# Two-layer cross-attention in one planned program: the norm of layer 0 cut into steps that either ACT or DVE may take

## The diff under test

`yy` keeps only the addition out of the bank, and the squares become a step of their own, `sq`, which ACT or DVE may take. On ACT it is the function Square with a sum as second output. Its unused result goes into `AO` in place of `ynT`, so `yy` no longer waits for the `W1` of the group before, and the next group's `o1`, which writes `AO`, waits for `sq`. The addition of 1e-6 moves from DVE into `yyp` on POOL, as an instruction of its own ahead of the power. `hhi` and `xn` may be taken by ACT or DVE. For `xn` on ACT (Identity with scale and bias) POOL's `rstdp` gets a second instruction, `nb` = -mu * rstd; `mu` is stored negated. All numbers that place the steps are new (about 400 of them; two lines are shown), and so is the order on every engine.

```diff
-WIN = (-45.9, 19.0)
+WIN = (-46.7, 19.8)
-LATE = (-2.5, -10.5, 3.25, -7.75, 3.5, 16, 8.5, -4.75)
+LATE = (-2.5, -13, -5, -14.75, -7, 1.75, 11, 9.5)
...
-        add("hhi", g, on=A, at=at(), after=[("lh", g) if g else ("h0",)] + (
+        add("hhi", g, on=A + P, at=at(), after=[("lh", g) if g else ("h0",)] + (
...
-            add("o1", g, c, on=A, at=at(), after=[("o0", g, c), ("xol", g - 1) if g else None],
+            add("o1", g, c, on=A, at=at(), after=[("o0", g, c), ("sq", g - 1) if g else None],
...
-        add("yy", g, on=A, at=at(), after=[("O", g), ("xop", g)] + ([("W1", g - 1, c) for c in range(4)] if g else []),
+        add("yy", g, on=A, at=at(), after=[("O", g), ("xop", g)],
             empties=(("O", g), "other"))
-        add("yyp", g, on=G, at=at(), after=[("yy", g)])
+        add("sq", g, on=P + A, at=at(), after=[("yy", g)])
+        add("yyp", g, on=G, at=at(), after=[("sq", g)])
...
-        add("xn", p, on=A, at=at, after=[("rstdp", p)] + (
+        add("xn", p, on=A + P, at=at, after=[("rstdp", p)] + (
...
 # DVE
-                    t = own(e.tensor_tensor(yy[:, :, :], bank[place["O", g]][:, :].rearrange("p (u n) -> p u n", u=2),
-                                            xo[:, :, :], ALU.add))
-                    w.wait_ge(dve_own, t)
+                    e.tensor_tensor(yy[:, :, :], bank[place["O", g]][:, :].rearrange("p (u n) -> p u n", u=2),
+                                    xo[:, :, :], ALU.add).then_inc(dve_steps, 1)
+                elif name == "sq":
+                    g, = key
+                    w.wait_ge(*done("yy", g))
                     for u in range(2):
-                        t = own(e.tensor_tensor_reduce(ynT[0][:, u, :], yy[:, u, :], yy[:, u, :], 1.0 / 256, 0.0,
-                                                       ALU.mult, ALU.add, ss[:, u:u + 1]))
-                    w.wait_ge(dve_own, t)
-                    e.tensor_scalar(rr[:, :], ss[:, :], 1e-6, None, ALU.add).then_inc(dve_steps, 1)
+                        t = e.tensor_tensor_reduce(AO[:, u, :, :].rearrange("p b t -> p (b t)"), yy[:, u, :],
+                                                       yy[:, u, :], 1.0 / 256, 0.0, ALU.mult, ALU.add, ss[:, u:u + 1])
+                    t.then_inc(dve_steps, 1)
...
 # ACT
+                elif name == "sq":
+                    g, = key
+                    w.wait_ge(*done("yy", g))
+                    for u in range(2):
+                        t = e.activation(AO[:, u, :, :].rearrange("p b t -> p (b t)"), yy[:, u, :], ACT.Square,
+                                         scale=0.0625, accum_out=ss[:, u:u + 1])
+                    t.then_inc(act_steps, 1)
...
+                    e.activation(xnrm[p % 2][:, :], X1[p % 4][:, :], ACT.Identity, bias=nb[:, 0:1],
+                                 scale=rstd[:, 0:1]).then_inc(act_steps, 1)
...
 # POOL
-                    w.wait_ge(*done("yy", g))
-                    e.tensor_tensor(rr[:, :], rr[:, :], sm("mh"), ALU.pow).then_inc(pool_steps, 1)
+                    w.wait_ge(*done("sq", g))
+                    e.tensor_scalar(ss[:, :], ss[:, :], 1e-6, None, ALU.add).then_inc(pool_own, 1)
+                    own[0] += 1
+                    w.wait_ge(pool_own, own[0])
+                    e.tensor_tensor(rr[:, :], ss[:, :], sm("mh"), ALU.pow).then_inc(pool_steps, 1)
...
-                    e.tensor_tensor(rstd[:, :], rstd[:, :], sm("mh")[:, 0:1], ALU.pow).then_inc(pool_steps, 1)
+                    e.tensor_tensor(rstd[:, :], rstd[:, :], sm("mh")[:, 0:1], ALU.pow).then_inc(pool_own, 1)
+                    own[0] += 1
+                    w.wait_ge(pool_own, own[0])
+                    e.tensor_tensor(nb[:, :], mu[:, :], rstd[:, :], ALU.mult).then_inc(pool_steps, 1)
```

More of the change, by code:

```diff
@@ L25 @@
 TABLE, LOAD = dict(gelu="gelu", E="exp", sexp="exp"), 1290
-WIN = (-45.9, 19.0)
-HEADAT = -126
-PREP = 15
-LATE = (-2.5, -10.5, 3.25, -7.75, 3.5, 16, 8.5, -4.75)
-STAY = dict(full=0.3, rows=0, grid=2, cols=2, rows32=0.3, cols32=0.3)
-PREFER = (0, 1)
+WIN = (-46.7, 19.8)
+HEADAT = -935
+PREP = 16
+LATE = (-2.5, -13, -5, -14.75, -7, 1.75, 11, 9.5)
+STAY = dict(full=2, rows=0.6, grid=0, cols=4, rows32=0.3, cols32=0)
+PREFER = (0, 2)
 QUOTA = dict(S=6, Z=4, other=6)
-KEEP = 4
+KEEP = 32
 SPARE = 0
@@ L122 @@
     "yea": (482, 590), "gelu": (1824, 1920), ("W1e", "ACT"): (745, 860), ("W1e", "DVE"): (600, 685), "E": (970, 1070), "U": (1150, 1235), ("qe", "ACT"): (745, 860), ("qe", "DVE"): (604, 690),
-    "hhi": (900, 980), ("hlo", "DVE"): (1550, 1630), ("hlo", "POOL"): (2500, 2550), "mk": (210, 290), ("whi", "ACT"): (530, 640), ("whi", "DVE"): (400, 480), ("wlo", "DVE"): (620, 700), ("wlo", "POOL"): (1240, 1290),
+    ("hhi", "DVE"): (900, 980), ("hhi", "ACT"): (970, 1090), ("hlo", "DVE"): (1550, 1630), ("hlo", "POOL"): (2500, 2550), "mk": (210, 290), ("whi", "ACT"): (530, 640), ("whi", "DVE"): (400, 480), ("wlo", "DVE"): (620, 700), ("wlo", "POOL"): (1240, 1290),
     ("Qe", "DVE"): (802, 890), "qs": (400, 500), "smax": (608, 692), "sn": (85, 169),
@@ L126 @@
     ("w2h", "ACT"): (530, 640), ("w2h", "DVE"): (400, 480), ("w2l", "DVE"): (620, 700), ("w2l", "POOL"): (1240, 1290), "Me": (601, 683), "WSe": (600, 680), "uue": (250, 330), "Mg": (400, 480), ("xo", "DVE"): (400, 480), ("xo", "ACT"): (500, 620), ("xol", "DVE"): (900, 980), ("xol", "POOL"): (1200, 1240),
[2 rows of a table removed]
[2 rows of a table added]
     "X": (590, 672), "N": (72, 150), "fin": (400, 480), ("Np", "DVE"): (610, 694),
     ("snp", "POOL"): (1015, 1060), "xop": (2260, 2310),
-    "yyp": (707, 720), "gsp": (1240, 1280), "rstdp": (502, 541), ("Np", "POOL"): (1020, 1070),
+    ("sq", "ACT"): (900, 1020), ("sq", "DVE"): (1150, 1240), "yyp": (1000, 1040), "gsp": (1240, 1280), "rstdp": (800, 840), ("Np", "POOL"): (1020, 1070),
 }
@@ L997, in _ @@
                     w.wait_ge(*done("o0", g, c))
+                    if g:
+                        w.wait_ge(*done("sq", g - 1))
                     e.scalar_tensor_tensor(AO[:, :, 2 * c:2 * c + 2, :],
@@ L1034, in _ @@
                     w.wait_ge(*done("xop", g))
-                    if g:
-                        w.wait_ge(*last([("W1", g - 1, c) for c in range(4)]))
-                    t = own(e.tensor_tensor(yy[:, :, :], bank[place["O", g]][:, :].rearrange("p (u n) -> p u n", u=2),
-                                            xo[:, :, :], ALU.add))
-                    w.wait_ge(dve_own, t)
+                    e.tensor_tensor(yy[:, :, :], bank[place["O", g]][:, :].rearrange("p (u n) -> p u n", u=2),
[3 more added lines that the diff above has]
+                    w.wait_ge(*done("yy", g))
                     for u in range(2):
-                        t = own(e.tensor_tensor_reduce(ynT[0][:, u, :], yy[:, u, :], yy[:, u, :], 1.0 / 256, 0.0,
-                                                       ALU.mult, ALU.add, ss[:, u:u + 1]))
-                    w.wait_ge(dve_own, t)
-                    e.tensor_scalar(rr[:, :], ss[:, :], 1e-6, None, ALU.add).then_inc(dve_steps, 1)
+                        t = e.tensor_tensor_reduce(AO[:, u, :, :].rearrange("p b t -> p (b t)"), yy[:, u, :],
+                                                       yy[:, u, :], 1.0 / 256, 0.0, ALU.mult, ALU.add, ss[:, u:u + 1])
+                    t.then_inc(dve_steps, 1)
                 elif name == "yed":
@@ L1078, in _ @@
                     w.wait_ge(*done("X1", p // 2))
+                    if p and runs["xn", p - 1] == "ACT":
+                        w.wait_ge(*done("xn", p - 1))
                     t = own(e.bn_stats(st6[:, :], X1[p % 4][:, :]))
@@ L1085, in _ @@
                     t = own(e.tensor_scalar(dd[:, :], bank[place["avg", p]][:, 0:1], mv[:, 0:1], None, ALU.subtract))
-                    e.tensor_copy(mu[:, :], bank[place["avg", p]][:, 0:1])
+                    e.tensor_scalar(mu[:, :], bank[place["avg", p]][:, 0:1], -1.0, None, ALU.mult)
                     w.wait_ge(dve_own, t)
@@ L1100, in _ @@
                         w.wait_ge(*done("wlo", 3))
-                    e.tensor_scalar(xnrm[p % 2][:, :], X1[p % 4][:, :], mu[:, 0:1], rstd[:, 0:1], ALU.subtract,
+                    e.tensor_scalar(xnrm[p % 2][:, :], X1[p % 4][:, :], mu[:, 0:1], rstd[:, 0:1], ALU.add,
                                     ALU.mult).then_inc(dve_steps, 1)
@@ L1223, in _ @@
                     e.copy(aos[0][:, :, :, :], AO[:, :, :, :]).then_inc(act_steps, 1)
+                elif name == "sq":
[5 more added lines that the diff above has]
+                    t.then_inc(act_steps, 1)
+                elif name == "hhi":
+                    g, = key
+                    w.wait_ge(d_h, 16 * (g + 1))
+                    if g:
+                        w.wait_ge(*last([("K", g - 1, 0), ("K", g - 1, 1), ("Q", g - 1), ("V", g - 1, 0),
+                                         ("V", g - 1, 1)]))
+                    e.copy(hh[0][:, :, :, :], hraw[:, :, :, :]).then_inc(act_steps, 1)
+                elif name == "xn":
+                    p, = key
```

(9 more changed lines are left out.)

3 lines of the change are left out of this document (2 added, 1 removed), and 140 rows, old and new, of tables (COST, SHIFT).

## What the kernel has to compute

```python
# layer 0 (latents x, context ctx; 16 heads of 16)
h  = concatenate([ctx, x], axis=1)
q  = x @ q_w + q_b;  k, v = split(h @ kv_w + kv_b)
a  = softmax(where(mask, q @ k.T / 16, -inf)) @ v
y  = a @ out_w + out_b + x
yn = y * rsqrt(mean(square(y), axis=-1) + 1e-6) * postnorm_w     # the norm in question
x1 = gelu(yn @ w1 + b1) @ w2 + b2 + x
# layer 1 (input x1 as 64 channels x 256 columns, 8 heads of 64)
mu, var = mean(x1), var(x1)                                      # over a whole batch
xn = (x1 - mu) * rsqrt(var + 1e-5) * gamma + beta                # the second norm in question
out = x1 + Wo @ softmax(q(xn) @ k(ctx) / 8) @ v(ctx) + bo
```

## Baseline

| | us |
|---|---|
| median of the runs | 615.79 |
| time of the profiled execution | 617.08 |
| span of that execution, first to last instruction | 615.3 |
| PE busy | 575.9 |
| DVE busy | 558.1 |
| ACT busy | 494.9 |
| POOL busy | 419.0 |

### Its profile

How to read it: one execution, slowest core, us unless ns; L and a number is a source line. 1 busy time by engine, 2 the same in 40 slices (tenths; PEclk the granted TensorE clock), 3 DMA queues, 4 the chain that set the end, 5 groups by cost and what they waited for, 6 DMA issues and landing times.

```text
span 615.3 us, 20844 instructions
## 1 busy us (share of the span) xinstructions
PE 575.9 (94%) x8436; PEld 466.8 (76%) x8436; DVE 558.1 (91%) x1099; ACT 494.9 (80%) x1863; POOL 419.0 (68%) x399
## 2 busy tenths in 40 slices
PE   5799989899999999999999999999999999998794
PEld 4689867787888787787878788787877787776663
DVE  5857888999999999999999999989899999999983
ACT  2747868998799778998799788997889887967860
POOL 2632476696668857697578757696767867776762
PEclk9859989999999999999999999999999999998988
DMA  8312110111111111121011111101010111010110
GB/s 268 85 37 63 58 53 2 36 34 30 28 37 54 36 44 29 34 65 36 22 43 54 45 37 29 29 26 45 19 44 20 36 46 45 19 35 16 41 28 10
DMA packets 50080, 26.44 MB, mean 43 GB/s; under 512 B 38048, under 2 KB 48320, under 8 KB 49984
## 3 DMA queue, kind: packets, MB, share of 16 engines
q1 hardware_dynamic: 49984, 25.11, 15.2%
HBM read 22.99 MB, written 2.10 MB: 41 GB/s over the span
## 4 chain that ended last, share of the span: by engine, by line
PE 69%; DVE 18%; POOL 5%; ACT 4%; DMA 3%; issue 2%; SPq 0%
PE bank L652 66%; DVE nm L1116 4%; POOL E1b L1348 3%; DVE E1b L1127 3%; PE bank L773 3%; DMA E1b<-in_w 2%; DVE nm L974 2%; DVE QS L1109 1%; ACT E1b L1279 1%; DVE E L984 1%; DVE PT L992 1%; POOL gs L1339 1%; POOL E L1308 1%; DVE ynT L1041 1%; ACT E L1200 1%
## 5 line engine op out<-in xcount | busy, mean ns | idle before, releaser
L1348 POOL TENSOR_TENSOR E1b<-E1b,rs 128x512 f32<-128x512 f32 x256 | 264.8, 1060 | 95.6 <-DVE rs L1122 95.2
L1279 ACT ACTIVATE E1b<-bank,nm 128x256 f32<-128x256 f32 x512 | 236.9, 497 | 33.4 <-DVE nm L1116 32.6
L1116 DVE TENSOR_REDUCE nm<-bank 128x2 f32<-128x512 f32 x256 | 164.4, 677 | 8.0 <-PE bank L652 7.4
L1127 DVE STREAM_TRANSPOSE E1b<-E1b 128x1024 f32<-128x1024 f32 x128 | 155.8, 1226 | 4.8 <-POOL E1b L1348 4.4
L652 PE MATMUL bank<-ctx,QS 64*128 64x256 f32 x1024 | 136.7, 399 | 4.4 <-DVE rr L1044 2.3
L652 PE MATMUL bank<-E1b,CT 32*64 32x256 f32 x4096 | 122.5, 386 | 12.9 <-issue 4.6
L652 PEld LDWEIGHTS bank<-E1b,CT 32*64 32x64 f32 x4096 | 94.3, 135 | 36.1 <-issue 8.7
L1279 ACT ACTIVATION_READ_ACCUMULATOR E1b<-bank,nm 128x1 f32 x512 | 116.8, 228 | 0.0
L652 PEld LDWEIGHTS bank<-ctx,QS 64*128 64x128 f32 x1024 | 93.9, 189 | 29.2 <-issue 4.9
L1200 ACT ACTIVATE E<-bank,nm 128x128 f32<-128x128 f32 x256 | 91.2, 410 | 8.6 <-DVE nm L974 8.5
L1200 ACT ACTIVATION_READ_ACCUMULATOR E<-bank,nm 128x1 f32 x256 | 63.8, 249 | 0.0
(11 more groups left out here) (112 smaller groups left out, 813.5 us busy)
## 6 DMA issues: line engine op xcount, KB each, us to landing
CT<-in_hT SPq DMA_DIRECT2D x256, 32.0 KB, 1.8
hraw<-in_hT SPq DMA_DIRECT2D x8, 512.0 KB, 3.5
ctx<-in_ctx SPq DMA_DIRECT2D x32, 128.0 KB, 2.7
xnat<-in_xn SPq DMA_DIRECT2D x8, 256.0 KB, 2.8
E1b<-in_w SPq DMA_DIRECT2D x2, 1024.0 KB, 9.7
out<-y SPq DMA_DIRECT2D x16, 128.0 KB, 1.7
E1b<-in_kvw SPq DMA_DIRECT2D x2, 256.0 KB, 4.7
mski<-in_msk SPq DMA_DIRECT2D x32, 1.0 KB
```

The source lines that it names most:

```text
L1116: e.tensor_reduce(nm1[:, u % 16, :], bank[place["S", u]][:, :].rearrange("p (i t) -> p i t", i=2), AX.X, ALU.max, negate=True).then_inc(dv ...
L1127: e.transpose(E1b[:, k:k + 2, :, :], E1b[:, k:k + 2, :, :]).then_inc(dve_steps, 1)
L1279: t = e.activation(E1b[:, r, i, :], bank[bk][:, i * 256:(i + 1) * 256], ACT.Exp, bias=nm1[:, r, i:i + 1], scale=1.0, accum_out=sum1[:, r, ...
L1348: e.tensor_tensor(E1b[:, u % 16, :, :], E1b[:, u % 16, :, :], rs1[:, u % 16, :].unsqueeze(2).to_broadcast([128, 2, 256]), ALU.mult).then_i ...
```

## Expected

PE was taken as the bound in the middle (busy 451.07 of 458.80 us), so gains lay mainly at the ends. Terms 4.0 + 0.5 + 2.0 = 6.5 us less, from the 615.79 median to 609.3; range 603 to 617.5.

## Measured

Change in run time: -1.1%.

| | before | after |
|---|---|---|
| median of the runs, us | 615.37 (4 runs, 614.62 to 616.93) | 607.25 (4 runs, 605.75 to 608.61) |
| ratio, 95% interval | | 0.9888 (0.9852 to 0.9924) |
| time and span of the profiled execution | 617.08, 615.3 | 606.93, 605.1 |
| mean granted clock of it | 0.969 | 0.986 |

The changed kernel takes 8.1 us less; the forecast was 609.3, the range 603 to 617.5. The page of after, against the earlier trace rows: DVE is 8.7 us lighter, ACT 9.7 heavier, PE 5.6 lighter for the same 8436 matmuls.

The account below looks back on a forecast made before the run.

Parts of the forecast that it names:

- not the same: No-difference rival: squares on ACT delay the `qe` that the first `S` needs; 614.8 us, chance 0.23.
- DVE's idle moments in the middle: Larger-gain rival: DVE's freed 14 us remove all PE idle time in the middle; 600.7 us, chance 0.12.
- The three places that were charged: Norm of group 1, middle and end: 4.0 + 0.5 + 2.0 = 6.5 us less.
- The norm of group 1: Layer 1's first `S`: starts 2.3 us earlier, plus 1.7 of 3.7 us idleness and low clock; 4.0 us gained.
- late next: Before layer 1's first `S`: `qe` would be the next late step, leaving about 1 us of PE idleness.
- The middle: 97.8 to 556.6 us: lighter DVE frees 1.6 us of PE idleness, less 1.1 for mode changes; 0.5 us gained.
- mode changes: Middle stretch: 12 more changes of PE's tiling mode, costing 1.1 us.
- The estimate of 7 us: DVE's gain if seven `gs` casts each wait about 1 us for POOL: 7 us, not 14; middle gains nothing.
- The chains of the norms: Extra POOL instruction per norm, 0.71 us per group, hidden behind other products; nothing charged, 5.6 us if uncovered.
- The end: `Z` of batch 29 starts 2.6 us earlier and gives back DVE's waits of 2.45 us; 2.0 us gained.
- The first 84 us: Start of the kernel: new order of loads and weight casts; nothing charged, 2 us to either side.
- Rival 3: Slower: ACT stands at the squares, delaying exps and PE, 1.5 us for each of seven groups; 619.8 us, chance 0.15.

Follow-up runs that it names:

- the start alone: Kernel before, with only the small products of layer 1's weights moved ahead of group 0's first `o`, eviction of `M` early on DVE: 611.24 us, ratio 0.9959.
- all three places busy: Kernel before, with constant transposes filling PE's waits at the start, ahead of layer 1's first `S` and at the end: 609.11 us, ratio 0.9926.
- PE kept busy in both kernels: Constant transposes in PE's waits: kernel before, filled at start, first `S` and end, 609.11 us; changed kernel, filled at start and end, 603.07 us.
- the three edits in the old order: Kernel before with squares of groups 1 to 7 on ACT, weight products before first `o`, last `S` behind `Z` of batch 29: 611.65 us, ratio 0.9959.

## Review

### Why the prediction was right, point by point

The total came out 2 us better than forecast, and no rival: not the same, not slower, and not by DVE's idle moments in the middle. The three places that were charged gave 6.8 us in the profiles for the 6.5 said; that they meet so well is in part luck, for only the first gave what it gave by the way described, and the start, charged with nothing, gave another 3.4.

- **The norm of group 1** (-4.0 said, -4.5 in the profiles). The first `S` comes 2.6 us earlier behind `q` (2.3 said); of the 3.7 I took 1.7, and it was 1.9. Where the clock stayed at 1.00, this place takes 12.85 us with the late bank (the start alone) and 12.86 (all three places busy): so of the 4.5, 2.0 us were the clock and 2.5 the wait, near to the split of the sum. That the clock's part was there in full is the luck of one execution. What failed is what I called late next: I expected 1 us of idleness ended by `qe`. ACT's first `qe` does end just ahead of the `S`, at 82.42 + 0.88 = 83.30, but a `t` fills PE's time until then.
- **The middle** (-0.5 said, +0.4). The idle time fell by 2.0 us (1.6 said), and PE is 2.4 us busier, where I had 1.1 for mode changes. That these alone make the 2.4 was not tested. DVE shed 8.7 us and not 14 (the terms as listed add up to 15): the seven `gs` cost 5.6 and not 4.4, `xn`, `Qe` and `hhi` gave 8.3 and not 10.1, and the rest is spread over small rows that I had not listed, the largest 1.5 of a low part of layer 0's output. The estimate of 7 us, worked out from the Trainium skill, SBUF — State Buffer, section "Who interferes with whom", came nearer, but not by its reason: the `gs` took 679 ns on average against 635, where waits for POOL of 1 us each had been assumed. But what the relief is worth was undervalued: without it the new order takes 7.2 us more, 3.8 at equal clock. The 1.6 us priced an order that stays, and this one was built on the relief.
- **The chains of the norms** (nothing charged): right. `y` waits 0.2 us in all.
- **The end** (-2.0 said, -2.8 measured), right in size and wrong in its reason. The `Z` of batch 29 does start earlier, 43.0 us behind the last `W2` and not 47.0, though it still waits 2.81 us, not 1. The step that failed is that an earlier `Z` gives back DVE's waits: that edit alone moved the last `Z` by 0.6 and the median by nothing measurable. With PE kept busy in both kernels, 0.5 us is left of the difference. So most of it was the clock: a lower one made the `Z` in the kernel before 6.12 us long, and DVE waited 1.70 us for it; with that `Z` at 3.71, in the order of before, DVE's timeline lists no wait for PE there.
- **The first 84 us** (0 said, 2 to either side; -3.4 in the profiles, -2.5 with PE kept busy in both, at the same mean clock of 0.86 from 20 to 44 us). This is the term that was mis-sized. I wrote that the change takes nothing out of that chain; but it puts the products of the weights ahead of the first `o`, where PE idled 1.65 us. Alone in the order of before that gave 0.3 to 4.7 us by its interval. How much of the 3.4 it is stays open, since the start varies by itself: four kernels with the start of before reached `q` at 80.91 to 86.08 us, five with the new one at 79.74 to 82.50.
- **Rival 3** (ACT held at the squares) is refuted here: 0.8 us in four waits, not 1.5 us a group. In the old order there was more of it: 3.1 us, 1.6 of them at once.

What stays open is why the three edits in the old order give 3 us and the new order 8. The 3.9 us between their profiles (609.6 and 605.7) spread over start 1.0, norm 0.7, middle 0.4 and end 1.8. Nor was any other part of the change undone alone: eight `xn` and one `hhi` on ACT, and the new places of all other steps, are untested as causes.

### What to carry to other kernels

Cut both traces at the same program steps and compare waits and clock separately: idle time of PE can be paid twice, as the wait and as slower matmuls behind it, in one execution more than in another. Compare runs of a kernel at the same mean clock before a difference of 0.5% is believed. And an engine's relief can't be priced from the old order's idle moments if the order is found anew: undo the one step in the new order to see what it carries.
